# Latent attention: the score of the next unit ahead of a query tile's first value products

## The chip, the cores and the metric

The kernel runs on one core of a Trainium2 chip. The metric is the device time of one execution in microseconds, lower is better: 2611.51 us median of three runs (2609.6 to 2611.68). Times of single instructions come from one profiled execution of the same kernel.

## What is computed

Two transformer layers on x of 4 x 1024 x 256. Layer 0 is a windowed attention and then a block of causal latent attention and a mixture of experts; layer 1 is a rotary attention and another mixture of experts. The change lies in the latent attention alone, which has 16 heads, a latent of 32 values and 32 rotary values for each key:

```python
ckv = x @ Wkva                                  # latent (32) and rotary part (32) of each key
kv = (kv_latent @ Wkvb).reshape(b, t, H, NOPE)  # keys and values of every head from one latent
q = concat([q_nope, rope(q_rope)]); k = concat([kv, rope(k_rope)])
att = softmax(causal(q @ k.T / sqrt(64)))       # 1024 x 1024, 16 heads
y = (att @ v) @ Wo                              # v: kv, its rotary half zero
```

## The kernel before

Five phases follow each other; `latent_attention` is the second. Products are made of float32r parts, a high and a low one, so that most of them are issued several times.

**Steps and units.** The phase is cut into 64 steps, 16 for each of the 4 sequences. A step m takes 4 heads and two query tiles of 128 rows: tile p and tile 7 - p, where p = m mod 16 // 4 is called its *position* here (`LatentPlan.pos`). Causality leaves tile p with p + 1 key tiles and tile 7 - p with 8 - p, so that each step has 9 *units* (one query tile against one key tile, 4 heads): the units of the first tile (t = 0) and then those of the second (t = 1). Unit u = 9m + i is the i-th of step m. Each position occurs in 16 steps, 8 of even and 8 of odd m.

**What a unit costs each engine.** TensorE: `score(u)` (lines 1643 to 1662) writes 128 x 512 scores into one of four banks, `S2[s % 2]` with s = u // 2 and half u % 2: a mask product where the tile is diagonal (L1657), then the products of L1659 and L1661; the row maximum comes in as a 65th row of `QB`. ScalarE: `exp_high(s)` (L1488) and `exp_full(s)` (L1492) for each *pair* of units. VectorE: `low(s)` subtracts the one from the other, unit by unit (`Plo`, L1253), and so frees the bank. TensorE: `weigh(u)`, the *value products* (four matmuls, L1672), adds probabilities times values into the single bank `O`. When a tile's last unit has been weighed, ScalarE copies `O` out (`evacuate`, L1500).

**Order on TensorE** (lines 1699 to 1717), written out by hand. Slot u issues `score(u)`; then products for the row maxima of the coming steps (`maximum`, L1635 and L1639); then `weigh(u - 4)` (`LAG` = 4); then in some slots a query projection (i = 1), `max_turn` (i = 4, L1596), an output projection (i = 5 and 7 of every fourth step, L1602) or a piece of the next sequence.

**Waits.** `score(u)` waits until unit u - 4 has its `Plo` (`lowered >= u - 3`), since it takes over that bank. `weigh(u)` waits for its own `Plo`, and where it opens a tile (k = 0) also for the copy of the tile before out of `O` (`evacuated`). The first score of a step waits for the row maxima (`mready`).

**The maxima's way to the next step.** `max_turn` (i = 4) transposes them; on ScalarE's queue `max_row` copies them (L1471) and stores them in HBM (L1475); `max_down` (placed at i = 6) loads them as a row of `QB` when the store has landed (L1481); the next step's first score needs this load.

**Order on ScalarE** in a slot: `exp_high` (odd u only), `evacuate`, `exp_full` (odd u only), `max_row` at i = 4, `max_down` at i = 6. As 9 is odd, i = 4 is the second unit of a pair in odd steps and the first in even ones: only in odd steps do two exponentials stand ahead of `max_row` in its slot. In a step of position 0 the first tile has one unit, weighed at i = 4, so that its evacuation stands in that slot too: in odd steps between the two exponentials.

Of the kernel before, what the change touches and what calls it, by code (L numbers as in the profile page):

```python
# [848 lines left out]
class LatentPlan:  # L849
# [91 lines left out]
    def jobs(self, m, i):  # L941
# [4 lines left out]
                out += [(self.before(n) + j, n, x) for j, x in enumerate(self.chunks(n)) if lo <= j < hi]  # L946
        return out

    def evacuated(self, u):

        u -= self.LAG
        if 0 <= u < self.STEPS * self.UNITS and self.unit(u)[3]:
            return 2 * self.unit(u)[0] + self.unit(u)[1]
        return None


def latent_attention(nc, sems, X, Ud, ROWSd, ident, identb, causal, eps, W, K, nxt):
    L = LatentPlan()
    UNITS, LAG = L.UNITS, L.LAG
    with ExitStack() as ctx:  # L960
# [76 lines left out]
        def piece_of(number, chunk):  # L1037
            t, h0, h1, k0, k1 = chunk
            bank = MX[:, number % 2 * HALF:number % 2 * HALF + (h1 - h0) * (k1 - k0) * P]
            return bank.rearrange("p (h k) -> p h k", h=h1 - h0)  # L1040
# [12 lines left out]
        def _(sp):  # L1053
# [68 lines left out]
            for m in range(L.FIRST, L.LAST + 1):  # L1122
# [15 lines left out]
                if L.is_step(c):  # L1138
                    sp.wait_ge(evacuated, 2 * c + 2)
                    if c >= 2:  # L1140
                        sp.wait_ge(sready[c % 2], 16 * (c // 2))
                    sp.dma_start(SD[c % 2, 0:1], Osb[64:65, c % 3, :, 0:2 * P]).then_inc(sstored[c % 2], 16)
                    sp.dma_start(SD[c % 2, 1:2], Osb[0:1, c % 3, :, 2 * P:]).then_inc(sstored[c % 2], 16)
# [289 lines left out]
        def _(a):  # L1433
# [60 lines left out]
            def evacuate(group):  # L1494
                m, t = group // 2, group % 2
                last = m * UNITS + (UNITS - 1 if t else L.pos(m))
                a.wait_ge(weighed, last + 1)
                if t == 0 and m >= 3:
                    a.wait_ge(ylow, m - 2)
                a.activation(Osb[:, m % 3, t, :], O[:, :], ACT.Copy).then_inc(evacuated, 1)  # L1500
# [50 lines left out]
        def _(pe):  # L1551
# [26 lines left out]
            def query(n):  # L1578
                b, grp = n // 16, n % 4
                by, count = L.freed("query", n)  # L1580
                if by:
                    pe.wait_ge(freed[by], count)
                if n % 16 == 0:
                    pe.wait_ge(freed_a, L.after("piece", (b, 3)))
                for blk in range(2):
                    for k in range(KC):
                        mm = pe.matmul(PJ[:, blk * 2 * P:(blk + 1) * 2 * P].rearrange("p (t q) -> p t q", t=2),
                                       wp[:, k, grp, blk, :], two(rT[:, b % 2, k], n),
                                       start=(k == 0), stop=(k == KC - 1))
                mm.then_inc(filled, 1)  # L1590

            def max_turn(n):
                by, count = L.freed("max", n)
                pe.wait_ge(freed[by], count)
                pe.wait_ge(joined, n + 1)
                pe.transpose(PJ[0:8, 0:P], negmax[:, n % 2, 0:8], ident[:, :]).then_inc(filled, 1)  # L1596
# [9 lines left out]
            def out(quad, t):  # L1606
                by, count = L.freed("out", (quad, t))
                pe.wait_ge(freed[by], count)
                pe.wait_ge(ylow, 4 * quad + 4)
                out_part(quad, t, range(L_PAIRS)).then_inc(filled, 1)  # L1610

            def out_last(quad):
                for t in range(2):
                    by, count = L.freed("out", (quad, t))
                    pe.wait_ge(freed[by], count)
                for grp in range(3):
                    pe.wait_ge(ylow, 4 * quad + grp + 1)
                    for t in range(2):
                        out_part(quad, t, range(2 * grp, 2 * grp + 2))
                pe.wait_ge(ylow, 4 * quad + 4)  # L1620
                for t in range(2):
                    out_part(quad, t, range(6, L_PAIRS)).then_inc(filled, 1)

            def maximum(number, n, chunk):
                t, h0, h1, k0, k1 = chunk
                b, bank = n // 16, piece_of(number, chunk)
                diagonal = k1 == L.tile(n, t) + 1
                if number == L.before(n):
                    pe.wait_ge(qready[n % 4], 32 * (n // 4 + 1))
                    if n % 16 == 0:  # L1630
                        pe.wait_ge(kdup, 32 * (b + 1))
                if number >= 2:
                    pe.wait_ge(reduced, number - 1)
                if diagonal:
                    pe.matmul(bank[:, :, (k1 - k0 - 1) * P:], identb[:, :],  # L1635
                              causal[:, None, :].broadcast_to([P, h1 - h0, P]), start=True, stop=False,
                              skip_group_check=True)
                for h in range(h0, h1):
                    mm = pe.matmul(bank[:, h - h0, :], QA[:, n % 4, h, t, :], KK[:, b % 2, k0 * P:k1 * P],  # L1639
                                   start=not diagonal, stop=(h == h1 - 1), skip_group_check=diagonal)  # L1640
                mm.then_inc(maxed, 1)

            def score(u):
                m, t, k, diagonal = L.unit(u)
                b, s = m // 16, u // 2
                bank = S2[s % 2][:, u % 2 * HALF:(u % 2 + 1) * HALF].rearrange("p (h q) -> p h q", h=4)
                if u % UNITS == 0:
                    pe.wait_ge(mready[m % 2], 16 * (m // 2 + 1))
                    if m % 16 == 0:
                        pe.wait_ge(klo, 2 * b + 2)  # L1650
                        pe.wait_ge(freed_v, L.after("piece", (b, L.VALUE)))
                if u == 0:
                    pe.wait_ge(wlow, 2)
                if u >= 4:
                    pe.wait_ge(lowered, u - 3)
                if diagonal:
                    pe.matmul(bank, identb[:, :], maskT[:, None, :].broadcast_to([P, 4, P]), start=True,  # L1657
                              stop=False, skip_group_check=True)
                pe.matmul(bank, KK[:, b % 2, k * P:(k + 1) * P], QA[:, m % 4, :, t, :], start=not diagonal,  # L1659
                          stop=False, skip_group_check=diagonal)  # L1660
                pe.matmul(bank, KL[:, b % 2, k * P:(k + 1) * P], QB[:, m % 4, :, t, :], start=False, stop=True,  # L1661
                          skip_group_check=diagonal).then_inc(scored, 1)

            def weigh(u):
                m, t, k, last = L.unit(u)
                b, s = m // 16, u // 2
                pe.wait_ge(lowered, u + 1)
                if k == 0 and (m, t) != (0, 0):
                    pe.wait_ge(evacuated, 2 * m + t)
                for odd in range(2):  # L1670
                    for part, src in enumerate((Phi, Plo)):
                        mm = pe.matmul(O[:, odd * 2 * P:(odd + 1) * 2 * P].rearrange("p (j q) -> p j q", j=2),  # L1672
                                       V[:, b % 2, k, 64 - 64 * odd:192 - 64 * odd],
                                       src[:, s % 3, u % 2, odd::2, :],
                                       start=(k == 0 and odd == 0 and part == 0),
                                       stop=(last and odd == 1 and part == 1), skip_group_check=True)
                mm.then_inc(weighed, 1)
# [20 lines left out]
            pe.wait_ge(consts, 4)  # L1698
            for m, i in steps:
                u = m * UNITS + i  # L1700
                if L.is_step(m):
                    score(u)
                for job in L.jobs(m, i):
                    maximum(*job)
                if 0 <= u - LAG < L.STEPS * UNITS:
                    weigh(u - LAG)
                if i == 1 and L.asks(m + 3):
                    query(m + 3)
                if i == 4 and L.is_step(m + 1):
                    max_turn(m + 1)  # L1710
                if (m, i) == (L.LAST, 5):
                    out_last((m - 6) // 4)
                elif i in (5, 7) and m % 4 == 2 and 6 <= m < L.LAST:
                    out((m - 6) // 4, (i - 5) // 2)
                at = L.piece(m, i)
                if at:
                    piece(*at)
# [1345 lines left out]
```

## Time and profile before

| | |
|---|---|
| runs before | 2609.6, 2611.51, 2611.68 us; median 2611.51 |
| profiled execution | 2615.5 us, its span 2613.7 us |
| mean granted TensorE clock | 0.965 |
| TensorE matmul busy | 2391.2 us (91%) |
| VectorE busy | 1814.0 us (69%) |
| ScalarE busy | 1348.6 us (52%) |
| main loop of the latent attention | from about 437 to 1500 us of the span |

The profiled execution is one execution, 4 us above the median. A busy matmul here runs from its start to a modelled end, and the next one starts before that end: distances between starts tell how long TensorE needs for a piece of work, and a pause between starts is partly hidden in the busy time. Idle time of another engine costs nothing by itself.

### The profile page before, as it was taken

The page shows a single profiled execution, that of the slowest core. Times are in us where ns is not written, and L with a number is a line of the kernel's source. Part 1 is how long each engine was busy: PE and PEld are TensorE (multiplying, and loading weights), DVE is VectorE, ACT ScalarE, POOL GpSimd, SP SyncE. Part 2 cuts the span into 40 slices and gives each one's busy share as a digit, 9 for nine tenths or more (in the row PEclk, how much of TensorE's full clock was granted, in tenths as well). Part 3 has the DMA queues.
Part 4 walks back from the last instruction along what each step waited for, and adds up shares of the span by engine and source line. Part 5 has one row for each costly group of instructions (what it writes and reads, how often), then busy time and mean ns, then how long its engine had stood idle before and what let it go on. Part 6 is the DMA issues. An engine that isn't in the chain of part 4 may idle for free. (4 is left out here: it accounts for less than half of the span.)

```text
span 2613.7 us, 45553 instructions
## 1 busy us (share of the span) xinstructions
PE 2391.2 (91%) x16852; PEld 1972.2 (75%) x16852; DVE 1814.0 (69%) x3344; ACT 1348.6 (52%) x2031; POOL 927.5 (35%) x1046
## 2 busy tenths in 40 slices
PE   6999868999999999999999969999678888999998
PEld 4777655777777777777777768888567776888887
DVE  6888874886778767876787656666566657666664
ACT  5666543766666666666666733332234433333322
POOL 1233333464546454645444321221346641010000
PEclk9999988999999999999999979999889998999999
DMA  4011104433343334333433252332301103221222
GB/s 142 27 35 52 30 30 133 124 107 106 100 143 107 96 110 142 107 105 90 139 106 108 63 181 68 97 100 74 129 9 35 35 31 129 42 76 40 77 58 41
DMA packets 193805, 223.83 MB, mean 86 GB/s; under 512 B 37400, under 2 KB 157232, under 8 KB 189936
## 3 DMA queue, kind: packets, MB, share of 16 engines
q1 hardware_dynamic: 191792, 220.38, 29.0%
q8 instruction: 135, 2.21, 0.4%
q14 instruction: 86, 0.70, 0.1%
q10 hardware_dynamic: 1792, 0.53, 0.1%
HBM read 150.95 MB, written 55.73 MB: 79 GB/s over the span
## 5 line engine op out<-in xcount | busy, mean ns | idle before, releaser
L1240 DVE TENSOR_REDUCE l_negmax<-l_mx 128x1 f32<-128x512 f32 (+3 forms) x608 | 391.7, 653 | 90.9 <-PE l_mx L1639 88.5
L1253 DVE TENSOR_TENSOR l_Plo<-l_s,l_Phi 128x512 fp32r<-128x512 f32 x576 | 368.6, 681 | 22.9 <-ACT l_s L1492 21.6
L1488 ACT ACTIVATE l_Phi<-l_s 128x1024 fp32r<-128x1024 f32 x288 | 295.1, 1025 | 170.8 <-PE l_s L1661 162.2
L1672 PE MATMUL l_o<-l_Phi,l_V 128*128 128x256 f32 x1152 | 308.6, 290 | 14.1 <-ACT l_Osb L1500 10.7
L1672 PE MATMUL l_o<-l_Plo,l_V 128*128 128x256 f32 x1152 | 299.7, 282 | 0.0
L1492 ACT ACTIVATE l_s<-l_s 128x1024 f32<-128x1024 f32 x288 | 295.0, 1024 | 0.0
L2788 ACT ACTIVATE m_hidhi<-m_h 128x512 fp32r<-128x512 f32 x168 | 106.2, 632 | 358.5 <-DVE m_h L2637 356.3
L1659 PE MATMUL l_s<-l_QA,l_KK 128*128 128x512 f32 x576 | 270.6, 470 | 10.5 <-DMA l_QB<-l_md 6.0
L1639 PE MATMUL l_mx<-l_KK,l_QA 128*128 128x512 f32 (+3 forms) x768 | 271.3, 393 | 8.3 <-DVE l_negmax L1240 2.9
L1672 PEld LDWEIGHTS l_o<-l_Phi,l_V 128*128 128x128 f32 x1152 | 218.9, 190 | 57.0 <-issue 28.5
L1661 PE MATMUL l_s<-l_QB,l_KL 65*128 65x512 f32 x576 | 228.5, 397 | 0.0
L1672 PEld LDWEIGHTS l_o<-l_Plo,l_V 128*128 128x128 f32 x1152 | 218.4, 190 | 12.4
L1392 POOL TENSOR_TENSOR l_Osb<-l_Osb,l_R 64x512 f32<-64x512 f32 x128 | 163.9, 1281 | 136.6 <-DMA l_R<-l_rd 131.0
L2641 DVE TENSOR_TENSOR m_hidlo<-m_h,m_hidhi 128x512 fp32r<-128x512 f32 x168 | 122.5, 729 | 105.5 <-ACT m_hidhi L2788 105.5
L2890 PE MATMUL m_a<-m_wdhi,m_hidhi 128*128 128x256 f32 x672 | 193.8, 288 | 0.1
L2890 PE MATMUL m_a<-m_wdhi,m_hidlo 128*128 128x256 f32 x672 | 189.8, 282 | 0.0
L2890 PE MATMUL m_a<-m_wdlo,m_hidhi 128*128 128x256 f32 x672 | 189.6, 282 | 0.0
L2794 ACT ACTIVATE m_sg<-m_g 128x512 f32<-128x512 f32 x168 | 99.5, 592 | 123.5 <-PE m_g L2877 123.4
L1639 PEld LDWEIGHTS l_mx<-l_KK,l_QA 128*128 128x128 f32 x768 | 141.4, 198 | 28.3 <-issue 7.5
L1376 POOL TENSOR_TENSOR l_rp<-l_rp,next_store 128x256 f32<-128x256 f32 x64 | 47.1, 735 | 322.5 <-DMA l_rps<-l_rp 322.2
L2629 DVE TENSOR_TENSOR m_sg<-m_sg,m_spread 128x512 f32<-128x512 f32 x124 | 89.2, 719 | 79.0 <-ACT m_sg L2794 70.6
L2637 DVE TENSOR_TENSOR m_h<-m_u,m_sg 128x512 f32<-128x512 f32 x168 | 116.1, 691 | 40.1 <-PE m_u L2877 18.1
(469 smaller groups left out, 6396.6 us busy)
## 6 DMA issues: line engine op xcount, KB each, us to landing
l_qd<-l_qs SPq DMA_DIRECT2D x256, 128.0 KB, 2.4
l_QA<-l_qd SPq DMA_DIRECT2D x64, 512.0 KB, 3.6
l_QB<-l_qd SPq DMA_DIRECT2D x64, 256.0 KB, 4.4
l_R<-l_rd SPq DMA_DIRECT2D x128, 128.0 KB, 2.9
m_spread<-m_combs SPq DMA_DIRECT2D x62, 256.0 KB, 5.1
m_spread<-m_combs SPq DMA_DIRECT2D x124, 128.0 KB, 5.1
xs<-next_store SPq DMA_DIRECT2D x32, 256.0 KB, 2.0
l_rps<-l_rp SPq DMA_DIRECT2D x128, 64.0 KB, 1.9
```

The lines of the kernel that those rows point to most:

```text
L1240: v.tensor_reduce(negmax[:, n % 2, at + h0:at + h1], piece_of(number, chunk), AX.X, ALU.max, negate=True).then_inc(reduced, 1)
L1253: v.tensor_tensor(Plo[:, s % 3, x].rearrange("p h q -> p (h q)"), S2[s % 2][:, x * HALF:(x + 1) * HALF], Phi[:, s % 3, x].rearrange("p h q ...
L1392: g.tensor_tensor(Osb[rows, r % 3, :, 0:2 * P], Osb[rows, r % 3, :, odd * 2 * P:(odd + 1) * 2 * P], R[rows, r % 2], ALU.mult).then_inc(nor ...
L1488: a.activation(Phi[:, s % 3].rearrange("p u h q -> p (u h q)"), S2[s % 2][:, :], ACT.Exp, scale=L_D ** -0.5).then_inc(exped, 1)
L1492: a.activation(S2[s % 2][:, :], S2[s % 2][:, :], ACT.Exp, scale=L_D ** -0.5).then_inc(exped, 1)
L1639: mm = pe.matmul(bank[:, h - h0, :], QA[:, n % 4, h, t, :], KK[:, b % 2, k0 * P:k1 * P], start=not diagonal, stop=(h == h1 - 1), skip_grou ...
L1659: pe.matmul(bank, KK[:, b % 2, k * P:(k + 1) * P], QA[:, m % 4, :, t, :], start=not diagonal, stop=False, skip_group_check=diagonal)
L1661: pe.matmul(bank, KL[:, b % 2, k * P:(k + 1) * P], QB[:, m % 4, :, t, :], start=False, stop=True, skip_group_check=diagonal).then_inc(scor ...
L1672: mm = pe.matmul(O[:, odd * 2 * P:(odd + 1) * 2 * P].rearrange("p (j q) -> p j q", j=2), V[:, b % 2, k, 64 - 64 * odd:192 - 64 * odd], src ...
L2637: v.tensor_tensor(h[:, n % 2, :], Ub[n % 2][:, :], sg[:, n % 2, :], ALU.mult).then_inc(mul, 1)
L2641: v.tensor_tensor(hidlo[:, n % 3, :], h[:, n % 2, :], hidhi[:, n % 3, :].bitcast(F32), ALU.subtract).then_inc(low, 1)
L2890: mm = pe.matmul(acc[q // 2][:, (q % 2) * C:(q % 2 + 1) * C], x[:, n % 3, q * P:(q + 1) * P], w[:, j, :], start=(j == 0 and q % 2 == 0 and ...
```

## The change

Two methods are added to the plan, and the loop on TensorE asks them which scores a slot issues. Where `weigh(u - 4)` opens a query tile, slot u issues `score(u + 1)` between the maxima and that weigh, and slot u + 1 issues no score of its own. An exception is a slot whose next unit is the first of a step: there nothing moves. The 64 steps open 128 tiles; without the very first and the 16 second tiles of position 3 (i = 8), 111 are left. Nothing else is changed: the same instructions with the same waits are issued, on TensorE alone in another order.

```diff
+    def opens(self, u):
+        return 0 < u < self.STEPS * self.UNITS and self.unit(u)[2] == 0
+
+    def scores(self, u):
+        out = [] if self.opens(u - 1 - self.LAG) and u % self.UNITS else [u]
+        if self.opens(u - self.LAG) and (u + 1) % self.UNITS:
+            out.append(u + 1)
+        return [x for x in out if 0 <= x < self.STEPS * self.UNITS]
...
             for m, i in steps:
                 u = m * UNITS + i
-                if L.is_step(m):
+                own = L.scores(u)
+                if u in own:
                     score(u)
                 for job in L.jobs(m, i):
                     maximum(*job)
+                if u + 1 in own:
+                    score(u + 1)
                 if 0 <= u - LAG < L.STEPS * UNITS:
                     weigh(u - LAG)
```

## Rows read from the trace of the kernel before

**Rows 1.** Busy time by engine, matmul clock, DMA share, over the loop's stretch

```profile
437.30:1500.00 1062.70, 1023.25 (x6122) 818.63 (x6122) 812.13 (x1565) 725.77 (x978) 519.29 (x579) 1.00 0.38 110
```

**Rows 2.** Who waited for whom: total us, times, longest us

```profile
PEld l_o L1672 <- DVE l_Plo L1253: 20.8, 36, 1.1
PE l_o L1672 <- ACT l_Osb L1500: 10.7, 36, 0.7
PEld l_s L1659 <- DMA l_QB<-l_md: 8.7, 12, 1.3
```

**Rows 3.** Timeline, step 10 (even, position 2), slot 4: start us, us, engine, line

```profile
602.89 1.28 DVE L1253 TENSOR_TENSOR l_Plo<-l_s,l_Phi 128x512 fp32r<-128x512 f32 x2
...
604.20 0.39 PE L1639 MATMUL l_mx<-l_KK,l_QA 128*128 128x512 f32 x1
...
604.81 0.36 PE L1672 MATMUL l_o<-l_Phi,l_V 128*128 128x256 f32 x1 [0.22 <-ACT l_Osb L1500]
```

**Rows 4.** Timeline, step 16 (even, position 0), slots 4 and 5

```profile
711.43 0.36 PE L1672 MATMUL l_o<-l_Phi,l_V 128*128 128x256 f32 x1 [0.29 <-ACT l_Osb L1500]
...
712.23 1.29 DVE L1253 TENSOR_TENSOR l_Plo<-l_s,l_Phi 128x512 fp32r<-128x512 f32 x2 [0.30 <-ACT l_s L1492]
...
712.55 0.39 PE L1639 MATMUL l_mx<-l_KK,l_QA 128*128 128x512 f32 x1
...
712.92 0.36 PE L1672 MATMUL l_o<-l_Phi,l_V 128*128 128x256 f32 x1
```

**Rows 5.** Timeline, step 21 (odd, position 1), slots 4 to 6

```profile
793.27 0.27 PE L1596 MATMUL l_pj<-ident,l_negmax 128*8 128x128 f32 x1
...
793.38 1.03 ACT L1492 ACTIVATE l_s<-l_s 128x1024 f32<-128x1024 f32 x1
...
794.33 0.25 ACT L1471 ACTIVATE l_mrow<-l_pj 8x128 fp32r<-8x128 f32 x1
...
794.60 0.40 PE L1659 MATMUL l_s<-l_QA,l_KK 128*128 128x512 f32 x1
...
795.07 0.40 PE L1639 MATMUL l_mx<-l_KK,l_QA 128*128 128x512 f32 x1
795.21 1.28 DVE L1253 TENSOR_TENSOR l_Plo<-l_s,l_Phi 128x512 fp32r<-128x512 f32 x2
...
795.79 0.35 PE L1672 MATMUL l_o<-l_Phi,l_V 128*128 128x256 f32 x1 [0.32 <-ACT l_Osb L1500]
```

**Rows 6.** Timeline, step 17 (odd, position 0), slot 4 to step 18's first score

```profile
725.31 1.28 DVE L1253 TENSOR_TENSOR l_Plo<-l_s,l_Phi 128x512 fp32r<-128x512 f32 x2
725.44 0.39 PE L1639 MATMUL l_mx<-l_KK,l_QA 128*128 128x512 f32 x1
...
725.92 0.35 PE L1672 MATMUL l_o<-l_Phi,l_V 128*128 128x256 f32 x1
...
726.67 0.60 ACT L1500 ACTIVATE l_Osb<-l_o 128x512 f32<-128x512 f32 x1
...
728.11 0.25 ACT L1471 ACTIVATE l_mrow<-l_pj 8x128 fp32r<-8x128 f32 x1
...
728.45 0.27 ACTq L1475 DMA_DIRECT2D l_md<-l_mrow  x1
...
728.96 1.80 SPq L1087 DMA_DIRECT2D l_qd<-l_qs  x4
...
730.81 0.63 ACTq L1481 DMA_DIRECT2D l_QB<-l_md  x1
...
733.08 0.39 PE L1657 MATMUL l_s<-l_maskT,identb 128*128 128x512 bf16 x1 [0.94 <-DMA l_QB<-l_md]
```

**Rows 7.** Timeline, step 3 (odd, position 0): the maxima's store beside the query's

```profile
493.54 2.00 SPq L1087 DMA_DIRECT2D l_qd<-l_qs  x4
493.61 0.27 ACTq L1475 DMA_DIRECT2D l_md<-l_mrow  x1
...
496.27 0.63 ACTq L1481 DMA_DIRECT2D l_QB<-l_md  x1
```

## The prediction

> **What bounds the kernel now.** I read three views in turn. First the busy time by engine over the 1062.7 us of the loop [rows 1]: TensorE shows 1023 us of matmuls at a granted clock of 1.00 (the upper level, 2.4 GHz), VectorE 812, ScalarE 726. TensorE is the busiest engine, but that figure is made of modelled ends: a matmul of 512 columns is listed with 0.40 us, while the next starts 0.23 us after it (two of them take 0.47 us from 794.60 to 795.07 [rows 5]). So each pause may hide up to 0.17 us, and waits have to be read from starts.
>
> Second, who waited for whom [rows 2]. The value products waited for the copy of `O` 36 times, 10.7 us; their weight loads are put down to `Plo` for another 20.8 us, part of which is the same wait. That is what the change could win back: 10.7 us at least, and not more than 31.5.
>
> Third, the timeline where tiles begin. Two kinds of place are seen. In step 10 the maxima end at 604.43 (604.20 + 0.23), the value products start at 604.81, when `O` has been copied: 0.38 us of waiting [rows 3]. In step 17 the same gap is 725.67 to 725.92, 0.25 us [rows 6]; in the second tile of step 21 it is 795.30 to 795.79, 0.49 us [rows 5].
>
> **What moves, and what it now waits for.** The instructions stay the same: nothing is added or removed, no DMA and no other engine's order is touched. At 111 openings a score (0.47 us; 0.69 us, an estimate with the mask's third 0.23 us, where diagonal) goes ahead of four value products (725.92 to about 726.4, 0.47 us). It takes its wait along: it needs the `Plo` of unit u - 3, while the value products behind it need that of u - 4 only and, to open the tile, the copy of `O`. The gain at an opening is therefore the old wait less the new one, and the new one is read from `Plo`.
>
> *Even steps, first tile, positions 2 and 3.* In step 10 both `Plo` of the pair end by 604.17 [rows 3], before the maxima do. The score starts at once, its 0.47 us cover the 0.38 us, and the tile gains 0.38. Where long output projections or pieces of the next sequence follow, other engines are ahead by the time TensorE returns, and I let the gain stand: 4 such steps of position 2 and 3 of position 3, 7 x 0.38 = 2.7 us. Other openings with a ready `Plo` (second tiles of odd steps at position 2, the last two steps, a few more) have no row here; I put them at 2.2 us together, between nothing and 4. Sum of gains: 4.9 us.
>
> *Even steps, position 0.* The first tile opens at 711.43 after at least 0.29 us of waiting and would start its score at once. But the second tile opens one slot later: its score needs the `Plo` of unit 146, which ends at 712.23 + 0.68 = 712.91, while the value products started at 712.92 [rows 4]. What slot 4 wins, slot 5 waits for: 0, with 0.07 either way.
>
> *Even steps, position 1.* The openings I looked at have no wait worth a row; 0.
>
> *Odd steps, first tile.* In step 17 the score needs unit 154. Its `Plo` ends at 725.31 + 0.68 = 725.99 [rows 6], so that the score waits 0.32 us where the value products waited 0.25, and these start at 725.99 + 0.47 = 726.46 instead of 725.92: 0.54 us later, and the step 0.07 (0.13 with some latency) longer for TensorE itself. In the second tile of step 21 the new wait is 795.21 + 0.68 - 795.30 = 0.59 us against 0.49 [rows 5]. Such losses mostly reach no end: odd steps end in a wait for the maxima. Of scores without a mask, 12 waited for that load, 8.7 us [rows 2]; step 18's first score shows 0.94 us of it [rows 6]. I let 4 of the 8 odd steps of position 1 pass on 0.2 us, 0.8 us, and 0.4 for the remaining odd places.
>
> **What stands behind the delayed products.** At i = 4 `max_turn` follows the opening products, and the maxima's way to the next step begins there. In step 21 it starts at 793.27 and takes 0.27, but ScalarE's copy begins at 794.33, when the second exponential (793.38 + 1.03) ends [rows 5]. So there is 0.79 us of cover, and a delay of 0.54 to 0.6 us costs nothing; if that cover were gone, each further tenth would cost the 24 odd steps of positions 1 to 3 a tenth. In odd steps of position 0 there is no cover. There the opening products are the whole tile, its evacuation (726.67) stands on ScalarE between the two exponentials, and the second exponential, `max_row` (728.11) and the store (728.45) stand behind it [rows 6]. All of that moves 0.54 us back, 0.6 with the latency from `Plo` to TensorE. The load is issued when the store has landed (730.81), and the first score starts at 733.08, after waiting: the whole delay lands in the step. 8 x 0.6 = 4.8 us.
>
> The later store also meets another DMA. In step 17 it went out 0.51 us before the query's store on SP's queue (728.96) and landed by 730.81, 2.36 us [rows 6]; in step 3 it went out 0.07 us after it and took 2.66 us [rows 7]. Moved back by 0.55 us, step 17 is step 3: 0.30 us more, between 0 and 0.6, 8 x 0.3 = 2.4 us. The Trainium skill, "DMA: Bandwidth & Descriptors", section "Issuing engines are not separate DMA queues", says that DMAs started by any engine run on the same 16 DMA engines and interleave, so two queues do not keep these stores apart. The two rows agree in direction; by separate queues the 2.4 us would be nothing and the sum 1.1 us.
>
> **The sum.** Gains 2.7 + 2.2 = 4.9; losses 4.8 + 2.4 + 0.8 + 0.4 = 8.4. Net 3.5 us more. Against its own time the profiled execution, 2615.5 us, would become 2619.0; that execution lies 4 us above the median of the runs, and I carry the difference over: 2611.5 + 3.5 = 2615.0 us.
>
> **Rivals.**
>
> *The cover works as meant.* If the score were ready at most openings, the waits of [rows 2] would go: 10.7 to 31.5 us, say 20, which gives 2591. For it speaks step 10; against it, that in steps 16, 17 and 21 the `Plo` that the score needs ends after, or only just before, the value products started. 0.06.
>
> *The gains hold and the odd steps lose nothing.* If the evacuation in odd steps of position 0 were late for some other reason, or the next step's score were not held by the maxima, the 7.2 us there fall away and about 6 us are won, a little more than the term of 4.9 with its open half: 2605. Against it speaks that step 18's first score shows its wait. 0.09.
>
> *Slower: the maxima's way.* One mechanism, the delayed opening at i = 4 of odd steps. It decides where ScalarE's cover of 0.79 us is used up. If the moved score starts 0.2 us later than I read it (the Plo row moves with ScalarE, which moves with TensorE), the 24 odd steps of positions 1 to 3 lose too, say 0.15 us each, 3.6, and with 0.6 us of later landing in position 0 (4.8 instead of 2.4) the net is 3.5 + 3.6 + 2.4 = 9.5 us: 2621. For it speaks how little is left in step 21: 0.2 us. 0.27.
>
> *It doesn't do what it says.* Where the moved score waits until the copy of `O` is done anyway, the order changes and no time does: 2611.5. 0.05.
>
> **How the numbers follow.** The forecast has 0.53, with 2609 to 2617 as its own range: the landing between 0 and 0.6 us and the unseen gains between 0 and 4. A run of this kernel tells about 0.2%, 5.2 us, from no change. Forecast and last rival lie within it: 0.53 + 0.05 = 0.58. Faster: 0.06 + 0.09 = 0.15. Slower: 0.27. The range for 8 in 10 leaves out the first rival and the far end of the slow one: 2605 to 2622.
>
> **What would show it.** Right: in odd steps of position 0 the evacuation, the copy of the maxima and their store about 0.6 us later after the maxima products of slot 4, and a longer wait at the next step's first score; fewer waits of value products for the copy of `O`, and more waits of scores (L1657, L1659) for `Plo`; step 10's first tile 0.4 us shorter. Wrong: a copy of the maxima in odd steps of positions 1 to 3 that starts later than the exponential's end, first scores that no longer wait for the load in odd steps, or gains in even steps that come back as waits for `Plo` two slots later.

## The result, and the profile after

The changed kernel is faster by 0.25%: 2607.47 us median (2604.57 to 2610.29, 13 runs) against 2613.82 us (2607.55 to 2619.13, 13 runs) of the kernel before on the same chip, a ratio of 0.9975 with a 95% interval of 0.9966 to 0.9985, that is 6.4 us with 3.9 to 8.9. A second set of runs gave 0.9981 (0.9970 to 0.9992). The forecast was 3.5 us slower.

Two spans can mislead here. The profiled execution of after has a span of 2608.2 us, 5.5 less than before; but its loop, from the first score to the last value products, is only 3.1 us shorter (1059.1 against 1062.2), and the rest lies outside it, where nothing changed. Outside the loop, the fourteen profiled executions of this study differ by up to 9 us anyway (1543.3 to 1552.1). So the terms below are read from single steps: the time of a step is the distance from the start of its first score to that of the next step's. In after, all lines of this phase's engines stand 11 further down (L1672 is L1683, L1659 L1670, L1253 L1264); in the experiments they move by up to 12.

First the busy times of after over the loop. The columns, as in [rows 1], are the stretch, its length, then busy time with the number of instructions for TensorE's matmuls, its weight loads, VectorE, ScalarE and GpSimd, then the granted clock, the DMA engines' busy share and GB/s:

```profile
435.50:1494.70 1059.20, 1021.77 (x6119) 825.53 (x6119) 811.71 (x1565) 724.34 (x977) 518.69 (x579) 0.99 0.38 111
```

TensorE's busy time hardly moved. Then who waited for whom (total us, times, longest us). Before, the scores of L1659 waited for `Plo` as follows, beside [rows 2]:

```profile
PEld l_s L1659 <- DVE l_Plo L1253: 7.7, 17, 1.0
PE l_s L1659 <- DVE l_Plo L1253: 4.3, 13, 0.8
```

and after:

```profile
PEld l_s L1670 <- DVE l_Plo L1264: 48.4, 79, 1.2
PE l_s L1670 <- DVE l_Plo L1264: 20.4, 66, 0.8
PEld l_s L1670 <- DMA l_QB<-l_md: 4.5, 9, 0.9
PEld l_o L1683 <- DVE l_Plo L1264: 2.1, 4, 1.1
PE l_o L1683 <- DVE l_Plo L1264: 0.9, 1, 0.9
```

Value products hardly wait any more: the 10.7 us for the copy of `O` of [rows 2] are 0.5, the weight loads' 20.8 us are 2.1. The scores of L1670 wait instead, 20.4 us in 66 places where it was 4.3 us in 13 before, and their weight loads 48.4 us where it was 7.7. This exchange is what the change does nearly everywhere, and why it brings so little. A gain has to come from places where the exchange is uneven.

Step 10 is such a place, and there the forecast held. Timeline of after, its slot 4, which answers to [rows 3]:

```profile
602.31 0.39 PE L1650 MATMUL l_mx<-l_KK,l_QA 128*128 128x512 f32 x1
602.54 0.40 PE L1670 MATMUL l_s<-l_QA,l_KK 128*128 128x512 f32 x1
602.77 0.41 PE L1672 MATMUL l_s<-l_QB,l_KL 65*128 65x512 f32 x1
603.02 0.29 PE L1683 MATMUL l_o<-l_Phi,l_V 128*128 128x256 f32 x1
```

Scores and value products follow the maxima without a pause, where before 0.38 us passed. Steps 10, 26, 42 and 58 last 19.73 us on average instead of 20.26.

Step 17 is where the forecast saw most of its loss. Timeline of after, slot 4 to step 18's first score, beside [rows 6]:

```profile
723.83 0.40 PE L1650 MATMUL l_mx<-l_KK,l_QA 128*128 128x512 f32 x1
...
724.42 0.50 PE L1670 MATMUL l_s<-l_QA,l_KK 128*128 128x512 f32 x1 [0.19 <-DVE l_Plo L1264]
...
724.99 0.28 PE L1683 MATMUL l_o<-l_Phi,l_V 128*128 128x256 f32 x1
...
725.68 0.60 ACT L1511 ACTIVATE l_Osb<-l_o 128x512 f32<-128x512 f32 x1 [0.61 <-PE l_o L1683]
...
727.12 0.25 ACT L1482 ACTIVATE l_mrow<-l_pj 8x128 fp32r<-8x128 f32 x1
...
727.46 0.27 ACTq L1486 DMA_DIRECT2D l_md<-l_mrow  x1
...
729.80 0.63 ACTq L1492 DMA_DIRECT2D l_QB<-l_md  x1
...
731.71 0.39 PE L1668 MATMUL l_s<-l_maskT,identb 128*128 128x512 bf16 x1 [0.67 <-DMA l_QB<-l_md]
```

Counted from the start of slot 4's maxima, the evacuation moved from 1.23 to 1.85 us, the copy of the maxima from 2.67 to 3.29, the store from 3.01 to 3.63: 0.62 us later, as forecast. But step 18's first score moved from 7.64 to 7.88 only, 0.24. Between the store and that score 0.38 us have been won: 4.25 us instead of 4.63. In this step all but 0.02 of it lies behind the load (2.36 us from store to load before, 2.34 after); over the eight such steps about half lies ahead of it, as the means further down show. The first score's wait for the load got shorter, 0.67 us against 0.94, where the forecast had named a longer one as its sign.

### The profile page after: what moved, and what is told of

It is laid out like the page before. It is cut to its first block and busy times, and to the rows that moved or that the text cites. A ratio compares the mean times of both kernels' runs of the same rounds, so it can differ in the third digit from the quotient of the medians.

```text
span 2608.2 us, 45553 instructions
## 1 busy us (share of the span) xinstructions
PE 2389.4 (92%) x16852; PEld 1978.2 (76%) x16852; DVE 1813.3 (70%) x3344; ACT 1348.2 (52%) x2031; POOL 927.6 (36%) x1046
## 5 line engine op out<-in xcount | busy, mean ns | idle before, releaser
L1264 DVE TENSOR_TENSOR l_Plo<-l_s,l_Phi 128x512 fp32r<-128x512 f32 x576 | 369.0, 682 | 30.2 <-ACT l_s L1503 28.7
L1683 PE MATMUL l_o<-l_Phi,l_V 128*128 128x256 f32 x1152 | 302.0, 284 | 1.5 <-DVE l_Plo L1264 0.9
L1683 PE MATMUL l_o<-l_Plo,l_V 128*128 128x256 f32 x1152 | 299.3, 282 | 0.0
L1503 ACT ACTIVATE l_s<-l_s 128x1024 f32<-128x1024 f32 x288 | 295.7, 1027 | 0.0
L1670 PE MATMUL l_s<-l_QA,l_KK 128*128 128x512 f32 x576 | 272.5, 473 | 24.4 <-DVE l_Plo L1264 20.4
L1650 PE MATMUL l_mx<-l_KK,l_QA 128*128 128x512 f32 (+3 forms) x768 | 276.7, 400 | 7.0 <-DVE l_negmax L1251 3.5
L1683 PEld LDWEIGHTS l_o<-l_Phi,l_V 128*128 128x128 f32 x1152 | 219.1, 190 | 17.5 <-issue 8.0
L1683 PEld LDWEIGHTS l_o<-l_Plo,l_V 128*128 128x128 f32 x1152 | 218.2, 189 | 15.8
L1672 PE MATMUL l_s<-l_QB,l_KL 65*128 65x512 f32 x576 | 229.4, 398 | 0.0
L1670 PEld LDWEIGHTS l_s<-l_QA,l_KK 128*128 128x128 f32 x576 | 110.7, 192 | 60.9 <-DVE l_Plo L1264 48.4
```

The source lines that it names most:

```text
L1264: v.tensor_tensor(Plo[:, s % 3, x].rearrange("p h q -> p (h q)"), S2[s % 2][:, x * HALF:(x + 1) * HALF], Phi[:, s % 3, x].rearrange("p h q ...
L1503: a.activation(S2[s % 2][:, :], S2[s % 2][:, :], ACT.Exp, scale=L_D ** -0.5).then_inc(exped, 1)
```

## The experiments

Eight of the kernels are the changed kernel with a narrower `opens`, so that only some tiles get the new order; two are the kernel before with one pair of DMAs moved; two are the kernels themselves. None leaves out any part of the computation. Runs beside which a ratio stands were timed against the kernel before on the same chip.

**Halves of the change: even and odd steps.** The record let even steps win and odd steps lose.

```diff
-        return 0 < u < self.STEPS * self.UNITS and self.unit(u)[2] == 0
+        m, t, k, _ = self.unit(u)
+        return 0 < u < self.STEPS * self.UNITS and k == 0 and m % 2 == 0   # odd_steps: m % 2 == 1
```

> Only the openings of even steps move a score. Theory by position (from the two traces: even steps of position 2 gave 4.5 us, odd steps of position 2 gave 2.9, odd steps of position 0 cost 2.0): 4.5 to 6 us faster than the kernel before, ratio 0.9977 to 0.9983. Theory on record (even steps gain 4.9 us, odd steps cost 8.4): 4.9 us faster, ratio 0.998; the two part in odd_steps. Rival, gains of even steps are swallowed by the odd steps' wait for the maxima: under 2 us, ratio over 0.999.

> Only the openings of odd steps move a score. Theory by position: 2.9 us gained at position 2, 2.0 lost at position 0, the rest about 0: 0 to 2 us faster, ratio 0.999 to 1.000. Theory on record: 8.4 us slower, of which 7.2 in the 8 steps of position 0, ratio 1.003.

> The changed kernel once more, for a second profile of the same program beside the others on one chip. 6 us faster, ratio 0.9975. What differs between its two profiles step by step is what one execution can differ by: 0.3 us in steps that end in a wait for the maxima's load, 1 us and more where the granted clock falls after a value piece.

> The kernel before once more, for a second profile. Step by step it agrees with the first within 0.1 us, apart from waits for a DMA (0.3 us) and steps in which the granted clock falls (step 44 in the first profile: clock 0.58 between 1193 and 1197 us). If step 44 is clean here, 1.4 us of the difference between the two traces is no effect of the change.

Measured: even steps alone 0.9988 (0.9975 to 1.0001), 3.1 us; odd steps alone 0.9991 (0.9982 to 1.0001), 2.4 us; the whole change again 0.9981, 5.0 us; the kernel before again, one run of 2611.3 us. Neither half excludes zero by itself, but the odd steps exclude the loss of over 6 us that the record's sum gives them (4.8 + 2.4 + 0.8 + 0.4 less some gains at position 2). The record's account of odd steps fell.

**Positions.** The same filter with `self.pos(m) >= 2` and with `self.pos(m) < 2`.

> The change in the steps of positions 2 and 3 alone (64 - 32 of them). The record's sum: all its gains lie here, 4.9 us less the 0.4 for odd places, so 4.5 us faster than before and 8.0 us faster than the whole change would have been by its terms. New theory, from the steps read in both traces: 0.75 us at each of steps 8, 24 and 40 (the score covers the wait of the piece of the next sequence), 0.55 at 10, 26, 42 and 58, 0.2 to 0.48 at the odd steps of position 2, some 1 us in position 3: 7 to 8 us faster than before, and 1 to 2 us faster than the whole change. Rival to both: the parts do not add, since the whole change is what shifts the loop against its DMAs; then 6 us or less.

> The change in the steps of positions 0 and 1 alone. The record's sum: 8 x 0.6 us of delay and 8 x 0.3 us of later landing in odd steps of position 0, 0.8 us in odd steps of position 1, nothing in even steps: 8.0 us slower than before. New theory: the delay of 0.6 us is there, but the store of the maxima lands 0.25 us earlier and its load 0.2 us earlier, so that a step is 0.2 us longer: 8 x 0.2 plus 3 x 0.25 in position 1 and 0.8 in step 0, 2 to 3 us slower than before. Mean from the store's issue to the load's in odd steps of position 0: record 2.5 us (2.24 before and 0.3 more), new theory 2.0.

Positions 2 and 3: 0.9975 (0.9965 to 0.9984), 6.4 us faster. Positions 0 and 1: 1.0009 (1.0000 to 1.0018), 2.4 us slower, with 0 to 4.7. The record's 8.0 us slower is outside that interval; its 4.5 us faster lies within the other, at its edge. So the gain has the forecast sign and is some 40% larger than forecast, which this run alone does not tell from the forecast; the loss is a third of what was forecast, and its interval begins at nothing.

**First and second tiles.** At positions 2 and 3, with `t == 0` and with `t == 1`.

> The change at the first tiles of the steps of positions 2 and 3 alone. New theory: steps 10, 26, 42 keep 0.4 to 0.55 us of gain each (step 10: 20.25 before, 19.7 to 19.85), as the record had read it in step 10; steps 8, 24 and 40 gain nothing here (16.8 us), since their gain comes from the second tile, whose score runs while the piece of the next sequence waits. Time 2 to 4 us faster than before. The record: 7 x 0.38 = 2.7 us. Rival: steps 8, 24 and 40 are shorter here too (16.1), since an earlier first tile moves the whole step ahead of VectorE; then the piece's wait isn't what is won.

> The change at the second tiles of the steps of position 2 alone (second tiles of position 3 never move). New theory: steps 8, 24 and 40 gain their whole 0.75 us (16.8 before, 16.0 to 16.15), 9, 25 and 41 0.47 (15.46 before, 15.0), 11, 27 and 43 0.2; 3.5 to 4.5 us faster than before. The record put all second tiles and the other places without a row at 2.2 us, of which those of even steps at nothing: 1 to 2 us faster, and 16.8 us in steps 8, 24 and 40.

First tiles alone 0.9989 (0.9977 to 1.0001), second tiles alone 0.9982 (0.9971 to 0.9994), 2.9 and 4.7 us; the first interval takes in no change. The steps say it more sharply (mean us per step; steps in which the clock fell, see below, are left out):

| steps | before | again | after | again | first tiles | second tiles |
|---|---|---|---|---|---|---|
| 8, 24, 40 (even, pos. 2, with a piece) | 16.80 | 16.86 | 16.03 | 16.08 | 16.83 | 16.24 |
| 10, 26, 42, 58 (even, pos. 2) | 20.26 | 20.25 | 19.73 | 19.72 | 19.76 | 20.18 |
| 9, 25, 41 (odd, pos. 2) | 15.45 | 15.45 | 14.99 | 14.99 | 15.48 | 14.96 |
| 11, 27, 43 (odd, pos. 2) | 16.82 | 16.82 | 16.61 | 16.62 | 16.86 | 16.58 |
| 7, 23, 39 (odd, pos. 1) | 14.58 | 14.58 | 14.81 | 14.79 | 14.55 | 14.56 |

Steps 8, 24 and 40 win some 0.75 us each; the record had nothing there. Second tiles alone give 0.56 of it, first tiles alone nothing; what remains shows only with both moved, and single steps of the run of second tiles lie between 16.07 and 16.46, so that it may be scatter. The rival of the first run, that an earlier first tile brings these steps forward, falls with its 16.83. The trace shows how the second tile wins. Before, step 8 from slot 7 on (line L1562 is the first piece of the next sequence, which waits for VectorE's L1214):

```profile
576.87 0.36 PE L1672 MATMUL l_o<-l_Phi,l_V 128*128 128x256 f32 x1
576.89 1.27 DVE L1253 TENSOR_TENSOR l_Plo<-l_s,l_Phi 128x512 fp32r<-128x512 f32 x2
...
578.09 0.85 DVE L1214 TENSOR_SCALAR next_rows<-next_store,next_rstd 128x256 f32<-128x256 f32 x1
579.08 0.63 PE L1562 MATMUL l_pj<-ident,next_rows 128*128 128x128 f32 x4 [1.50 <-DVE next_rows L1214]
...
579.55 0.38 PE L1657 MATMUL l_s<-l_maskT,identb 128*128 128x512 bf16 x1
```

and after:

```profile
576.17 1.28 DVE L1264 TENSOR_TENSOR l_Plo<-l_s,l_Phi 128x512 fp32r<-128x512 f32 x2
...
576.91 0.39 PE L1668 MATMUL l_s<-l_maskT,identb 128*128 128x512 bf16 x1 [0.71 <-DVE l_Plo L1264]
...
577.60 0.28 PE L1683 MATMUL l_o<-l_Phi,l_V 128*128 128x256 f32 x1
...
578.34 0.63 PE L1573 MATMUL l_pj<-ident,next_rows 128*128 128x128 f32 x4
...
578.81 0.27 PE L1646 MATMUL l_mx<-causal,identb 128*128 128x256 bf16 x1
```

Before, TensorE stood still from 577.34 to 579.08 for rows that VectorE had not written. The moved score waits 0.71 us for `Plo`, worse than the value products it overtakes, but it spends its wait and its own 0.69 us inside that pause. The piece comes at the same distance from slot 7's score as before (3.13 us against 3.15), and behind it the score is already done. The late opening has no price there, because what stands behind it waits for something else. In steps 9, 25 and 41 the second tile is a place like step 10's: the moved score starts without a wait.

**What holds the maxima's store.** The DMAs around it in step 17, first before (the maxima's store goes out at 728.45 [rows 6]):

```profile
727.52 1.13 SPq L1149 DMA_DIRECT2D l_R<-l_rd  x2
```

and after:

```profile
725.91 1.13 SPq L1160 DMA_DIRECT2D l_R<-l_rd  x2
727.34 1.79 SPq L1098 DMA_DIRECT2D l_qd<-l_qs  x4
```

SyncE's loads of the reciprocal sums (`l_R`, two of 128 KB) are issued 0.93 us ahead of the store before and 1.55 after; the query's stores start 0.51 us behind it before and 0.12 ahead of it after. The record had looked at the second of these neighbours alone. Two kernels without any moved score take the first away: in `sums_behind_query` these loads are issued behind the query's stores in every step, in `sums_late` only in the odd steps of position 0.

```diff
+                late = L.is_step(m) and m % 16 in (1, 3)     # sums_behind_query: always
-                if L.is_step(r):
+                if L.is_step(r) and not late:
                     ... # waits, two loads of R
                 if L.asks(d):
                     store_query(d)
+                if L.is_step(r) and late:
+                    ... # the same waits and loads
```

> The kernel before, without any moved score; on SyncE's queue the two loads of the reciprocal sums (128 KB each) are issued behind the query's four stores instead of ahead of them. In odd steps of position 0 these loads then no longer stand 1.25 and 0.71 us ahead of the store of the maxima. New theory (the store is held by those loads, not by the query's store): the mean from its issue to the issue of the load behind it falls from 2.24 us to 2.0 or less. The record's theory (it is held by the query's store that follows it): it stays at 2.2 or grows, since the query's store now stands closer to it or ahead. If these sums are late for whoever uses them, the kernel as a whole may be slower; that does not bear on the landing.

> The kernel before, without any moved score; only in the odd steps of position 0 are the two loads of the reciprocal sums issued behind the query's four stores, so that all other steps stay as they are. New theory: with these loads gone from ahead of it the store of the maxima lands in 1.2 to 1.5 us instead of 2.24 where the query's stores begin 0.5 us behind it; the step itself is 0.5 to 1 us shorter where its successor waited for the load, and the next step may be longer by what its normalization waits for the later sums. Record's theory (the query's store holds the landing): 2.2 us or more.

`sums_behind_query` became 4.2% slower (1.0424, 1.0409 to 1.0438), since the normalization then waits for its sums (GpSimd 360.7 us for `l_R`, before 131.0); the mean from the maxima's store to their load fell to 1.62 us. In `sums_late` only the eight steps in question are changed. Its DMAs in step 17:

```profile
733.52 0.27 ACTq L1483 DMA_DIRECT2D l_md<-l_mrow  x1
734.03 1.79 SPq L1087 DMA_DIRECT2D l_qd<-l_qs  x4
...
734.75 0.63 ACTq L1489 DMA_DIRECT2D l_QB<-l_md  x1
...
735.92 1.13 SPq L1159 DMA_DIRECT2D l_R<-l_rd  x2
```

The query's stores stand where they stood before, 0.51 us behind the maxima's store, and the load behind it is issued after 1.23 us instead of 2.36. Over the eight places the mean from store to load is 2.25 and 2.22 us in the two profiles of before, 2.00 and 1.98 in the two of after, 1.95 with positions 0 and 1 alone, 1.39 in `sums_late`. The four kernels of this study that leave these steps unmoved and touch only positions 2 and 3 lie between 2.12 and 2.20. So the loads of the sums hold the store, and the delay carries it away from them.

The delay also carries it into the query's stores, and these can hold it too. In step 3 of `sums_late` no load of the sums is ahead, the query's stores start 0.11 us ahead, and the load is issued after 1.83 us:

```profile
493.73 1.78 SPq L1087 DMA_DIRECT2D l_qd<-l_qs  x4
493.84 0.27 ACTq L1483 DMA_DIRECT2D l_md<-l_mrow  x1
...
495.67 0.63 ACTq L1489 DMA_DIRECT2D l_QB<-l_md  x1
```

In these two kernels the sixteen places divide so: with one of the query's stores 0.05 to 0.2 us ahead, 1.83 to 2.02 us in four of five (1.41 in the fifth); with all of them behind, 1.23 to 1.62 in ten of eleven (1.89 in the last). In after they start ahead in seven of the eight places, with 1.89 to 2.34 us; in step 33 they start 0.29 behind, with 1.62. So the store left one neighbour and met the other, and it won because the one that it left had held it longer. That the query's stores set the 2.0 us of after is read from these places; no run moves them alone.

The kernel `sums_late` as a whole lost, 2628.9 us in its one run: the eight steps got 0.5 us shorter each, the steps behind all but the first of them up to 5 us longer.

**A narrower change.** Only where steps showed a gain: `self.pos(m) == 2 or self.pos(m) == 3 and m % 2 == 0`.

> The change in all steps of position 2 and in the even steps of position 3 alone: the places at which the traces show a gain. By the step tables 7 us faster than before (3 x 0.75, 3.5 x 0.55, 3 x 0.47, 3 x 0.2, some 1 us in position 3), that is 0.5 to 1 us faster than the whole change, which loses about 2.4 us in positions 0 and 1. Rival: the places with a gain and those without don't add, and the result is that of the whole change, 6 us, or less.

0.9967 (0.9954 to 0.9980, 6 runs), 8.6 us faster, the lowest ratio of all. Its interval overlaps that of the whole change, so that it beats it is possible, and not shown.

**Where the clock falls.** See the last section.

> The whole change except in steps 12, 28 and 44, where the long value piece of the next sequence is projected. If the stretches at a granted clock of 0.5 in steps 12 and 28 (three profiles with the moved scores there show both, three without them show neither) come from the moved score, steps 12 and 28 show 1.00 here and last 19.8 to 19.9 us, as before. If they come from an earlier part of the change or from chance, one or both show 0.5 again and last over 20.5 us. Time: within 1 us of the whole change either way, since the score at these steps wins 0.5 us and the lower clock costs 0.9 to 1.5.

One run: 2605.7 us, and the lower clock in steps 12, 28 and 44 although no score was moved in them.

## Why the prediction was wrong

*The exchange of waits: right.* Value products nearly stopped waiting and scores took over the waits, as the text said for most places; so its "10.7 us at least" that the change could win back was no lower bound. Even steps of positions 0 and 1 gave nothing either way (step 16: 14.66 us before, 14.70 after).

*Steps with an open `Plo`: right, a little small.* 0.38 us per step was forecast, 0.53 measured in the four steps of position 2 (0.50 with first tiles alone). At position 3, step 44 shows 19.87 us in the second profile of before and 19.38 in after, 0.49; in steps 12 and 28 the clock fell in both profiles of after, and the gain does not show.

*Places without a row, 2.2 us: right for those it names; one kind is missing.* The second tiles of the odd steps of position 2, which the text names, gave 3 x 0.47 and 3 x 0.21, 2.0 us. The second tiles of steps 8, 24 and 40 have no term in its sum, without a reason given, and these steps won 3 x 0.75 = 2.25 us. The step that failed is the look at the opening products alone, the old wait less the new one: by it these places lose. What counts is when the next instruction behind them that waits for another engine can start, and the piece could not start earlier in either order.

*Odd steps of position 0, delay 0.6 us each: right as a shift, wrong as a price.* Evacuation, copy and store were 0.62 us later in step 17. The text let "the whole delay land in the step"; 0.24 us did, and over the eight steps some 0.2 each (their mean is 15.49 and 15.57 us in the two profiles of before, 15.74 and 15.59 in those of after, 15.66 in `positions_0_1`). The next term says why.

*Later landing, 0.3 us each: wrong sign.* This is the term that was furthest off, and the main step that failed: 2.4 us of loss were forecast, and 8 x 0.45 = 3.6 us came back. It rested on two rows, 2.36 us in step 17 [rows 6] and 2.66 in step 3 [rows 7], read as "nearer to the query's store, so slower". The second profile of before has the same two steps at 2.59 and 1.92: the difference between those two rows was scatter. That the query's store can hold the maxima's was not wrong, as the places above show. What the text missed is the larger neighbour, the loads of the sums: it was not among the rows at all, though it is in the trace of before 0.93 us ahead of the store, and the same shift leaves it. With the store 0.24 us quicker (2.23 to 1.99) and the way from the load's issue to the next first score 0.21 us quicker (2.33 to 2.12; means of two profiles each), 0.62 us of delay leave 0.17 to the next score. Why the load got quicker, no run here shows. The record's 7.2 us became a cost that `positions_0_1` puts at 2.4 us for both positions together. The Trainium skill, "DMA: Bandwidth & Descriptors", section "Issuing engines are not separate DMA queues", was read rightly, and the traces agree with it: a store on ScalarE's queue falls from 2.36 to 1.23 us when loads on SyncE's queue go from ahead of it. The rule says that they meet; it does not say in which direction a shift moves the sum.

*Odd steps of position 1, 0.8 us: right at three steps, not seen in the sum.* Steps 7, 23 and 39 got 0.22 us longer each, 0.7 together. But over all eight such steps the two profiles of after lie 0.2 us below and 0.1 above the mean of before: others, steps 5 and 21 above all, got shorter.

*The slow rival: fell, but closely.* In step 21 of after `max_turn` (L1607) comes nearer to the copy behind it (L1482), but the copy still follows the exponential (L1503):

```profile
792.18 1.03 ACT L1503 ACTIVATE l_s<-l_s 128x1024 f32<-128x1024 f32 x1
...
792.76 0.27 PE L1607 MATMUL l_pj<-ident,l_negmax 128*8 128x128 f32 x1
...
793.12 0.25 ACT L1482 ACTIVATE l_mrow<-l_pj 8x128 fp32r<-8x128 f32 x1
```

It starts 0.94 us after that exponential's start, in [rows 5] 0.95. The cover of 0.79 us held, with 0.09 left of it; over the odd steps of positions 1 to 3 in after 0.04 to 0.16 us are left. The 0.2 us that this rival asked for would have passed it. The rival that came true is the one called "the gains hold and the odd steps lose nothing", given 0.09, and its reason was another than the text allowed for: not a late evacuation and not a score that doesn't wait, but transfers that became quicker, and a gain that had no term. Its "about 6 us", so near to the 6.4 measured, is luck: without the 7.2 us the text's own terms leave 4.9 - 0.8 - 0.4 = 3.7.

*The sum of what was seen.* Leaving out steps in which the clock fell, positions 2 and 3 give 3 x 0.75 + 4 x 0.53 + 3 x 0.47 + 3 x 0.21 + 0.5 (step 44) = 6.9 us, measured 6.4. Positions 0 and 1: 8 x 0.2 + 0.7 = 2.3, measured 2.4. Together 4.6 us, against 6.4 and 5.0 measured for the whole change, inside both intervals; these are some 5 us wide, so that the agreement tests no single term.

## What to carry to other kernels

A matmul moved ahead of a stalled one gains little where both wait for the same engine; it gains where an instruction further behind waits for something else anyway, so follow the queue past the moved pair to the next foreign wait. A delay on a path through DMAs is not passed on as it is: list every transfer in flight around it, with its offset on both sides, before giving the shift a sign: a shift that meets one transfer may leave another. A difference of 0.3 us between two single DMA rows is no price, as the same two rows of another profile can stand the other way round.

## What was not expected of the hardware

From the issue of a small store (8 x 128 values) to the issue of the load that waits for it took 1.23 to 2.67 us, with its neighbours on the other queue. Five of the eight places of `sums_late` have the same 1.23 or 1.24, so that the store itself may be quicker still. In `sums_late` the load then took 2.71 us on average to the next step's first score, instead of 2.29 and 2.36 in the two profiles of before. The moved loads now stand beside that one, so part of what is won at one transfer seems to be paid at the next; no run tests this.

TensorE's clock falls for 3.4 or 6.8 us here and there in the loop, to a granted clock of 0.50, the lower of its two levels (1.2 GHz of 2.4). Stretches of after around step 12 (columns as in [rows 1]):

```profile
644.00:648.00 4.00, 4.00 (x36) 3.82 (x35) 1.90 (x4) 2.54 (x3) 3.77 (x4) 1.00 0.57 147
648.00:652.00 4.00, 4.00 (x19) 3.22 (x19) 1.02 (x2) 1.42 (x3) 2.50 (x3) 0.60 0.37 132
```

and the matmuls of `sums_late` in its step 12, where no score was moved:

```profile
650.52 4.05 PE L1582 MATMUL l_pj<-l_wkva,l_rT 128*128 128x32 f32 x32
654.37 0.61 PE L1665 MATMUL l_s<-l_maskT,identb 128*128 128x512 bf16 x1
654.43 0.99 PE L1667 MATMUL l_s<-l_QA,l_KK 128*128 128x512 f32 x1
655.21 0.63 PE L1669 MATMUL l_s<-l_QB,l_KL 65*128 65x512 f32 x1
```

In the twelve profiles without moved DMAs it falls 25 times in the loop. 21 of these falls begin within 1.7 us of the last of the value piece's 32 narrow matmuls of 32 columns (L1582 above; steps 12, 28 and 44), which follow each other without a pause and are listed with 3.65 us at the higher clock; 512 columns behind them are listed with 0.61 to 0.63 us instead of 0.40. The other four begin within 1 us of the end of a pause of TensorE of 1.65 to 1.77 us (step 8 twice, step 24, step 0), and six of the seven of `sums_late` in steps with a pause of 1.2 to 3.0 us. A fall costs about 1.3 us (step 12 of after, 20.67, against 19.38 in step 44 without a fall) to 1.7 (before, 0.5 in step 44, 20.39 against 19.87, and 1.2 in the step behind it, 15.81 against 14.65).

I had taken it for a price of the moved score in these steps; `without_12_28_44` shows it in all three without that score, and `sums_late` in step 12 without any moved score. That clears the score moved there, not the change: the seven kernels that move the first tiles of the even steps of position 2 show 17 falls in 21 such steps, the other five 4 in 15. If the change makes them more frequent, it pays there for part of what it wins. What decides whether the clock falls is left open.
